# The 128 x 128 pair matrix allocated behind h1 in place of behind the small tables

## The edit

c_hl is allocated between h1 and sum_in and no longer behind c_mask. w_hl, x_hl, xT, x_raw and h1 stand ahead of it, with 65,536, 16,384, 16,384, 32,768 and 65,536 bytes per partition. At its old place it also had sum_in (8,192 bytes), pair_prod (4,096), ones (512), c_raw (128), row_is (128) and c_mask (16) ahead of it. c_hl itself has 1,024 bytes, so those six tensors move up by 1,024 bytes; par and all behind it stay where they were.

```diff
         h1 = sb("h1", [P, K2, TILES, NT])
+        c_hl = sb("c_hl", [P, 2, P], FP32R)
         sum_in = sb("sum_in", [P, TILES, NT])
         pair_prod = sb("pair_prod", [P, PROD, NT])
...
         c_mask = sb("c_mask", [P, DK])
-        c_hl = sb("c_hl", [P, 2, P], FP32R)
         NPAR = 3 * K2 + 3 * M2
```

## The program it belongs to

```python
gram = jnp.einsum('bnd,bmd->bnm', x, x)
pairs = gram[:, _IU, _JU]                       # 496 pairs, i < j
flat = x.reshape(x.shape[0], -1)                # 2048 x 2048
h = _batchnorm(jax.nn.relu(flat @ W1 + b1), g1, beta1)    # W1 2048 x 1024
h = _batchnorm(jax.nn.relu(h @ W2 + b2), g2, beta2)       # W2 1024 x 512
hof = h @ W3 + b3                                         # W3 512 x 64
inter = jnp.concatenate([hof, pairs], axis=1)
return inter @ Wc + bc
```

## Baseline

| what | value |
|---|---|
| median of three runs | 491.83 us (491.0 to 492.29) |
| profiled execution, its own time | 492.41 us |
| its span in the profile | 490.7 us |
| mean granted TensorE clock | 0.998 |
| PE, matmul, busy | 483.3 us (98%), x2360 |
| PEld, weight load, busy | 405.1 us (83%) |
| DVE (VectorE) busy | 346.8 us (71%) |
| ACT (ScalarE) and POOL (GpSimd) busy | 167.7 us and 168.6 us (34% each) |
| PE in the chain that ended last | 92% |
| loads of w_hl weights with x_hl, L539, L540, L541, x576 each | mean 188 ns each |
| matmuls with c_hl, L565 and L566, first and last start | 60.8 us and 264.3 us |

### One profiled run, no edit

One profiled execution on the slowest core, in us unless ns is written; L12 is line 12 of the kernel. 1 busy time (PEld: TensorE's weight loads), 2 busy tenths in 40 slices (PEclk: granted clock), 3 DMA queues, 4 the chain that ended last, 5 costly groups with the idle time before them and its releaser, 6 DMA issues.

```text
span 490.7 us, 7366 instructions
## 1 busy us (share of the span) xinstructions
PE 483.3 (98%) x2360; PEld 405.1 (83%) x2360; DVE 346.8 (71%) x592; ACT 167.7 (34%) x291; POOL 168.6 (34%) x154
## 2 busy tenths in 40 slices
PE   8899999999999999999999999999999999999996
PEld 8899888888888888888888888888888888888885
DVE  3896898799858986799879825843785574642576
ACT  4652733232222312353324222322433372342321
POOL 5895699954433444577970000000000000000000
PEclk9999999999999999999999999999999999999999
DMA  8999727700690049623940193078013000000000
GB/s 219 323 270 275 220 78 170 186 0 1 131 214 0 0 89 266 180 71 86 259 80 1 48 236 60 0 151 191 0 29 143 16 1 1 0 0 0 1 1 2
DMA packets 31636, 49.06 MB, mean 100 GB/s; under 512 B 2764, under 2 KB 11128, under 8 KB 31608
## 3 DMA queue, kind: packets, MB, share of 16 engines
q1 hardware_dynamic: 20368, 31.94, 25.8%
q10 hardware_dynamic: 11240, 16.78, 14.7%
HBM read 48.70 MB, written 0.01 MB: 99 GB/s over the span
## 4 chain that ended last, share of the span: by engine, by line
PE 92%; DMA 2%; DVE 2%; SPq 2%; issue 1%; ACT 0%; DVEq 0%; ACTq 0%
PE ps L539 29%; PE ps L540 29%; PE ps L541 28%; PE ps L565 3%; PE ps L566 3%; DMA h<-in_L_rec_W_dram 2%; SPq L270 1%; DVE x_hl L723 1%; SPq L247 1%; DVE sum_in L942 0%; PE ps L617 0%; DVE st L884 0%; ACT x_raw L525 0%; PE ps L651 0%; PE ps L656 0%
## 5 line engine op out<-in xcount | busy, mean ns | idle before, releaser
L539 PE MATMUL ps<-x_hl,w_hl 128*128 128x512 f32 (+1 forms) x576 | 212.3, 369 | 2.6 <-DVE x_hl L723 2.2
L540 PE MATMUL ps<-x_hl,w_hl 128*128 128x512 f32 (+1 forms) x576 | 211.7, 368 | 0.0
L541 PE MATMUL ps<-x_hl,w_hl 128*128 128x512 f32 (+1 forms) x576 | 210.8, 366 | 0.0
L539 PEld LDWEIGHTS ps<-x_hl,w_hl 128*128 128x128 f32 x576 | 108.4, 188 | 22.9 <-ACT x_hl L406 2.4
L541 PEld LDWEIGHTS ps<-x_hl,w_hl 128*128 128x128 f32 x576 | 108.6, 188 | 18.6
L540 PEld LDWEIGHTS ps<-x_hl,w_hl 128*128 128x128 f32 x576 | 108.5, 188 | 17.5
L406 ACT CAST x_hl<-xT 128x512 fp32r<-128x512 f32 (+1 forms) x96 | 55.9, 585 | 152.1 <-PE ps L541 81.0
L723 DVE TENSOR_TENSOR x_hl<-xT,x_hl 128x512 fp32r<-128x512 f32 (+1 forms) x96 | 70.2, 733 | 49.1 <-ACT x_hl L406 46.7
L362 POOL TENSOR_TENSOR w_hl<-h,w_hl 128x512 fp32r<-128x512 f32 x48 | 68.6, 1442 | 17.3 <-ACT w_hl L400 15.7
L723 DVE TENSOR_TENSOR x_hl<-h,x_hl 128x512 fp32r<-128x512 f32 (+1 forms) x48 | 40.8, 852 | 30.5 <-ACT x_hl L406 27.9
L368 POOL TENSOR_TENSOR xT<-xT,x_hl 128x512 f32<-128x512 f32 x32 | 44.0, 1375 | 37.8 <-DVE x_hl L723 36.6
(11 more groups left out here) (103 smaller groups left out, 353.3 us busy)
## 6 DMA issues: line engine op xcount, KB each, us to landing
h<-in_L_rec_W_dram SPq DMA_DIRECT2D x48, 256.0 KB, 6.6
x_raw<-in_r_x_dram SPq DMA_DIRECT2D x12, 1024.0 KB, 10.0
x_raw<-in_r_x_dram ACTq DMA_DIRECT2D x12, 1024.0 KB, 15.9
x_raw<-in_r_x_dram SPq DMA_DIRECT2D x8, 256.0 KB, 9.4
x_raw<-in_r_x_dram ACTq DMA_DIRECT2D x8, 256.0 KB, 10.4
x_raw<-in_L_rec_W_dram SPq DMA_DIRECT2D x1, 2048.0 KB, 9.1
x_raw<-in_r_x_dram ACTq DMA_DIRECT2D x8, 128.0 KB, 7.3
x_raw<-in_r_x_dram SPq DMA_DIRECT2D x8, 128.0 KB, 9.3
```

The costliest lines, as they stand in the source:

```text
L539: pe.matmul(acc, w_hi_ap, x_hi_ap, start=start, stop=False)
L540: pe.matmul(acc, w_hi_ap, x_lo_ap, start=False, stop=False)
L541: return pe.matmul(acc, w_lo_ap, x_hi_ap, start=False, stop=stop)
```

## Expected

TensorE was taken to bound the kernel where the pair matrix is used; with 0 us for the 128 loads the sum was 0 and the time stayed at 491.8 us. Predicted: 491.7 us, range 488.0 to 493.2 us.

## On the chip

Faster: a run takes 0.52% less time than it did.

| | before | after |
|---|---|---|
| median | 492.3 us (491.0 to 494.77, 20 runs) | 490.0 us (488.1 to 495.17, 20 runs) |
| ratio after to before, 95% interval | | 0.9948 (0.9928 to 0.9967) |
| profiled execution, its own time | 492.41 us | 488.1 us |
| its span | 490.7 us | 486.4 us |

The change makes the kernel faster by 0.5%: 0.0052 x 492.3 = 2.6 us, with an interval of 1.6 to 3.5 us (the two medians differ by 2.3 us). Both kernels have the same instructions, in the same order on each engine.

The account below looks back on a forecast made before the run.

Parts of the forecast that it names:

- main case: Whole kernel: the change has no net effect, sum 0, 491.7 us predicted; within 0.3% has a chance of 0.56.
- TensorE bounds the pair stage and only its spacing can move the end: Pair stage, 60 to 264 us: matmuls follow without gap, 230.7 ns each; only that spacing or a TensorE wait matters.
- The old address has no local cost: Pair stage, loads of c_hl: 187 to 188 ns like w_hl, beside the matmul before them; 128 x 0 = 0 us.
- The doubt: Pair stage: loads from the old address slow up to 896 matmuls by 4 ns; gain 3.6 us, end at 488.2 us.
- I think it likelier that the products, sums and their operands share memory with the stream there.: Pair stage: these, which the change leaves, rather than the old address of c_hl explain the 4 ns slower matmuls.
- The slower end: Pair stage: moved sum_in and pair_prod collide with the stream, 4 ns over half the stage, 493.6 us; slower by over 0.3%: 0.14.

## Review

### Why the prediction was right in its range and wrong in its main case

The main cause of the measured outcome: before, the pair matrix c_hl started 32 bytes past the phase (the start in the partition modulo 256) that x_hl and w_hl share, and TensorE, which bounds the kernel, loads those weights while columns of x_hl stream. A step of the pair stage is 14 matmuls, 12 of layer one and 2 with the pair matrix. Out of phase, the two loads per step made it last 3.227 us in place of 3.173. The change puts them in phase. 64 steps x 0.0534 us = 3.4 us of the stage, and the whole kernel went from 492.3 to 490.0 us, ratio 0.9948 (0.9928 to 0.9967). With c_hl at its old byte and all large tensors shifted by 32 bytes, the same 3.173 us and a ratio of 0.9940 (0.9916 to 0.9964) came; with c_hl in its new place but 32 bytes on, 3.227 us and 1.0004 (0.9990 to 1.0019).

- **TensorE bounds the pair stage and only its spacing can move the end.** Right. The step and nothing else in the stage changed; no wait appeared or went away on its path that amounts to more than about 1 us.
- **The old address has no local cost, so the term for the 128 weight loads of the pair matrix is 128 x 0 = 0 us, and the likeliest time is 491.7 us with 0.56 for "within 0.3%".** This step failed: the term measured 64 x 0.0534 = 3.4 us, and the time fell by 0.5%. The inference was from the loads' own durations (187 to 188 ns, like those of the other weights) and from the two matmuls with c_hl being spaced like their neighbours. The first reading was true and doesn't bear on the question. The second holds only roughly: these two were followed by the next matmul after 231 and 229 ns, the other twelve after 224 to 236 ns. The durations are the same after the change, while the stream sped up by 1.7%. And the neighbours were themselves delayed: with only the low block of the pair matrix out of phase, four distances in a row were 1 to 8 ns too long, then the pace was normal; with both blocks, 11 of 14 were disturbed. The right comparison was with matmuls in another stage, 226.7 ns.
- **The doubt: all matmuls of the stage are 4 ns slower than without pairs; if the old address disturbed the stream, that gives 3.6 us and 488.2 us.** This was the mechanism, and its size was right within 0.2 us: 3.4 us. It was only the doubt, with a chance of 0.30 for any gain over 0.3%. Not quite all matmuls of the stage were slower: 3 of the 14 distances were the normal 227 ns and one was 224.
- **"I think it likelier that the products, sums and their operands share memory with the stream there."** Wrong. In the kernel after VectorE does the same products and sums, busier in the same window (42.52 us against 41.66), and the pair stage paces like the stage without them. It does so too, at 3.173 us a step, with the pair matrix put in phase among the small tables and sum_in and pair_prod at their old addresses. The starts at full resolution could have told: before, each place of the step has the same distance in all 63 steps, within 1 ns, which other engines' work, spread unevenly over the stage, would hardly leave.
- **The slower end, 493.6 us, by sum_in and pair_prod colliding at new addresses.** It didn't come. With c_hl moved by 224 bytes among the small tables the ratio was 0.9925 (0.9900 to 0.9949), with sum_in and pair_prod moved as well 0.9948 (0.9928 to 0.9967), and both paced at 3.173 us a step.
- **The range, 488.0 to 493.2 us,** held the 490.0 us because it reached to the whole gain. That the likeliest time came within 1.7 us of the measured one says nothing for the mechanism behind it: all that was at stake was 3.4 us. At the other end the range stopped short of the 493.6 us of its own slower case.

The Trainium skill, "TensorE: Matmul & The Clock Gate", section "Step-by-step: what each phase is for", says that TensorE reads SBUF through two independent read ports, one for the streaming operand and one for the weights. Two ports may well be there, but they aren't independent in time by these runs: with x_hl moved by 32 bytes, and w_hl, from which all weights of the stage without pairs come, in its place, the distance between matmuls went from 226.7 to 233.3 ns. The tensors behind x_hl had moved by 128 bytes, which alone did nothing: with the same 128 bytes and w_hl moved by 32 as well, the distance was 226.7 ns. The same page, section "Back-to-back issue gap", gives 518 cycles for an isolated matmul of 512 columns; in phase, this kernel's float32r matmuls start 226.7 ns apart, 544 cycles at 2.4 GHz, and the measurement goes before.

What stays open is the mechanism under the period of 256 bytes, and whether for c_hl the distance to the columns or that to the other weights does more: wherever c_hl was out of phase while w_hl and x_hl agreed, it was out of phase with both. Shown, in the stage without pairs, is that weights all in phase with one another still slow down when the columns are not. That the columns aren't all of it is hinted at by the one execution with w_hl 160 bytes off x_hl and the pair matrix in phase with x_hl: its two loads saved nothing, the step took 3.267 us, 14 x 6.7 ns above 3.173.

### What to carry to other kernels

When TensorE is the bound, compare the distance between starts of full-size matmuls stage by stage, not the durations of loads or matmuls; a stage that is slower by 1 to 3% at the same clock, and whose distances repeat by place in the loop, points to where the operands lie. For float32r weights of 128x128 against 512 columns, as here, then make the start of every tensor used as weights differ from the start of the tensor streamed against it by a multiple of 256 bytes; other types and shapes weren't measured. A small table allocated ahead of such a tensor is enough to break that, and another one moved ahead of it is enough to mend it.

### What the hardware showed that was not expected

The pace of 512-column float32r matmuls by the start of the weights less that of the columns, modulo 256 bytes. A step is the 14 matmuls of the pair stage, 2 of them with the pair matrix, c_hl; its times are those of the full resolution of the trace:

| weights out of phase | bytes modulo 256 | step | above 3.173 us |
|---|---|---|---|
| none (three kernels, one with all starts 32 off) | 0 | 3.173 us | |
| low block of the pair matrix | 32 | 3.193 us | 0.020 us |
| both blocks | 192 | 3.200 us | 0.027 us |
| both blocks (two kernels) | 32 | 3.227 us | 0.053 us |
| both blocks | 128 | 3.253 us | 0.080 us |
| all 14, since x_hl moved | 224 for the 12 of w_hl, 96 for the pair matrix | 3.257 us | 0.083 us |
| the other 12, since w_hl moved | 160 | 3.267 us | 0.093 us |

The cost doesn't add up by loads. At 32 bytes one load out of 14 costs 0.020 us and two cost 0.053 us; where all loads are off alike, as in the stage without pairs, each costs 0.0067 us, at 160 as at 224 bytes. One reading is that most is paid where the phase switches between two loads; that was argued only, and no distance was measured both ways. Nor does the cost simply grow with the distance: 192, which is 64 the other way, is cheaper than 32. And the durations of the weight loads in the pair stage hide it all but once (192 ns at a distance of 128).
